# Fused attention: the rows of x and of the attention output are split on GpSimd and transposed by the DMA crossbar instead of by TensorE

## Chip, cores and metric
One core of one Trainium2 chip runs the whole program. The metric is the device time of one execution in microseconds (us), the median of several runs. Engines: PE is TensorE, DVE is VectorE, ACT is ScalarE, POOL is GpSimd, SP is SyncE, whose only task here is to issue DMAs.

## What is computed
A residual block of attention with 16 query heads over one shared key and value head. x is (2, 2048, 512) in fp32; the bias is (16, 2048, 2048), 268 MB, of which the causal half is read.

```
xn   = layernorm(x, g_in)
q    = (xn @ Wq) split into 16 heads of 64, * 64 ** -0.5
k, v = the two halves of xn @ Wkv        # one head each, shared by all query heads
k, v = with one learned key and value (cond) put in front
sim  = q @ k.T + bias[head]              # causal, and masked by a row of flags
out  = softmax(sim) @ v                  # heads side by side: 1024 columns
x    = x + layernorm(out @ Wo, g_out)
```

## The kernel before
**Tiles and turns.** The rows of both batch entries are worked in 16 tiles t = 0 to 15 of 128 rows (P = 128). Tile t attends to t + 1 blocks of 128 keys, in G = 1 to 4 groups of up to four blocks, so a late tile costs more than an early one. A tile has 16 heads x 2 batch entries = 32 steps, in four turns of eight steps (four heads). Turns 2 and 3 of each tile are written out ("peeled"); turn 1 is a hardware loop of one or two passes.

**One group.** PE makes the scores (L624, L626). DVE adds the bias and keeps a running minimum (`add_bias`, L1068). ACT takes the exponential (L758). PE transposes up to four 128x128 blocks against an identity (`turn_p`, L637). ACT copies them out of PSUM as the fp16 high half (L714), DVE makes the low half (L866), and PE multiplies both by v (L654 to L658). DVE adds the bias of a group `AHEAD + scored(t)` groups (7, 9, 11 or 13 for G = 1 to 4) ahead of the group that PE finishes. Precision is kept by writing every number as a sum of two fp16 halves.

**Bias.** SP loads one row of heads at a time (`load_bias`, L345). There are four slots of the buffer for t up to 7, and two from t = 8 on, so the load of head h waits until head h - 4 or h - 2 is added. GpSimd then masks the diagonal block of each head (`edge`, L426), and DVE's addition waits for it. The first four, three or two edges of the next turn (G = 1, 2, above) are issued right behind the end of a turn (`null_shifts`, L439), the others at the start of the next GpSimd turn.

**Units beside.** Work that belongs to the tile before or after is put between the groups of turns 2 and 3, at places from the list `BESIDE`, spread evenly. For tile t + 1: x (transposes of normalised x, L570), q 0 to 7, k, v (L559). For tile t - 1: att 0 to 3 (transposes of the attention output, L602) and out 0 to 3 (the product with Wo, L559). Each of these passes through one of the four PSUM slots that `turn_p` uses too: PE fills it, ACT takes the high half (L714), DVE the low half (L866). PE, ACT and DVE all carry out this order as it is written.

**GpSimd.** `normalise(t, it)` turns a turn's sums into the attention output: it ends with L475, and waits in between for a reciprocal that DVE makes. `normalise(t - 1, 3)` is done after turn 0 of tile t. `rows_out(t - 2)` (L482, L485: the last multiply and the residual) stands ahead of turn 2. `x_std` (L408, L409) makes the deviation of x of the next tile; `norm_x` (L990, DVE) applies it at the start of turn 2.

**SP's order in tile t** is: bias loads of turn 0 and the load of the next xin, bias loads of turns 1 and 2, those of turn 3, then the store of tile t - 2, the load of the residual of t - 1. One queue carries all this. The copy of q into qb goes out on ACT's queue.

At the start DVE finds the largest weights (`weight_maxes`), normalises x of tile 0, and GpSimd reduces the maxima over the partitions (L497); all scales and the split of the weights follow from that. At the end the last tile has no next one: `EPILOGUE`, the units att and out, runs by itself, while GpSimd still makes the rows of tile 14.

## Time and profile before
| | |
|---|---|
| time, median of 3 runs | 2059.78 us (2054.49 to 2060.59) |
| span of the profiled execution, which is the only time the profile gives for it | 2058.2 us |
| PE busy | 1873.7 us, 91% |
| DVE busy | 1791.7 us, 87% |
| ACT busy | 1534.4 us, 75% |
| POOL busy | 464.5 us, 23% |
| mean granted PE clock | 0.977 of full |
| moved by DMA | 184.31 MB, 90 GB/s |
| DVE waited for a masked bias (L426), in total | 43.9 us |

The span runs from the first to the last instruction. "Busy" is time in which an engine executed. In the views below a group of instructions has its count behind an x, the busy time and the mean duration of one, and then how long the engine stood idle just before it and which instruction ended that. All times in the timelines are from the start of the span.

### The profile page before, as it was taken

The numbers are of one execution on the slowest core, as the hardware profiler recorded it, in microseconds if no ns is written. First come the engines' busy times: TensorE is split into PE (matmuls) and PEld (weight loads), VectorE is DVE, ScalarE is ACT, GpSimd is POOL, SyncE is SP. The second block draws the span as 40 slices with busy tenths as digits, with TensorE's granted clock in tenths as the row PEclk, the third lists the DMA queues.
The fourth block names the chain that finished last, engine by engine and source line by source line (L and its number), as shares of the span: only waits on it lengthen the run. The fifth ranks groups of instructions, "written<-read, shape, count | busy, mean of one in ns | idle before, by whom it ended". The sixth has DMA issues, their size and how long they took to land. (4 is left out here: it accounts for less than half of the span.)

```text
span 2058.2 us, 67281 instructions
## 1 busy us (share of the span) xinstructions
PE 1873.7 (91%) x24000; PEld 1517.3 (74%) x24000; DVE 1791.7 (87%) x4608; ACT 1534.4 (75%) x3597; POOL 464.5 (23%) x879
## 2 busy tenths in 40 slices
PE   1478989899999989999999999999999999999997
PEld 0367767777787777877878778777877877787776
DVE  6577787888888979899899899899899899989995
ACT  1376676767777768788798797788788778878874
POOL 3043452322232213122112122112112112101213
PEclk9679999999999999999999999999999999999998
DMA  3022322232232222222222322322222222322220
GB/s 119 21 55 72 92 92 69 80 91 91 88 102 87 93 68 91 92 93 103 95 95 96 97 94 98 104 94 95 91 103 96 86 108 96 108 83 104 103 104 32
DMA packets 54365, 184.31 MB, mean 90 GB/s; under 512 B 5857, under 2 KB 12513, under 8 KB 51042
## 3 DMA queue, kind: packets, MB, share of 16 engines
q1 hardware_dynamic: 52112, 172.25, 24.9%
q10 hardware_dynamic: 2002, 8.73, 2.1%
q8 instruction: 156, 2.56, 0.5%
q14 instruction: 95, 0.78, 0.1%
HBM read 164.18 MB, written 8.39 MB: 84 GB/s over the span
## 5 line engine op out<-in xcount | busy, mean ns | idle before, releaser
L714 ACT ACTIVATE pth<-tp 128x512 f16<-128x512 f32 (+3 forms) x1280 | 674.5, 532 | 146.9 <-PE tp L637 136.7
L866 DVE SCALAR_TENSOR_TENSOR ptl<-tp,pth 128x512 f16<-128x512 f32 (+3 forms) x1280 | 773.4, 605 | 8.4 <-ACT pth L714 7.4
L637 PE MATMUL tp<-ident,ps 128*128 128x128 f32 x4352 | 726.9, 283 | 17.5 <-ACT ps L758 14.1
L758 ACT ACTIVATE ps<-ps,rowmin 128x1024 f32<-128x1024 f32 (+7 forms) x768 | 687.8, 896 | 25.3 <-DVE rowmin L1068 25.3
L654 PE MATMUL op<-v,pth 128*128 128x64 f16 x4352 | 517.6, 193 | 12.9 <-DVE ptl L866 12.5
L658 PE MATMUL op<-v,ptl 128*128 128x64 f16 x4352 | 514.4, 193 | 0.0
L656 PE MATMUL op<-v,pth 128*128 128x64 f16 x4352 | 513.5, 193 | 0.0
L624 PE MATMUL sp<-k,qa 128*128 128x512 f16 (+3 forms) x1280 | 452.2, 353 | 63.2 <-DVE rowmin L1068 55.1
L637 PEld LDWEIGHTS tp<-ident,ps 128*128 128x128 f32 x4352 | 477.6, 142 | 37.8 <-ACT ps L758 15.7
L1068 DVE CUSTOM_DVE_ANT_0 ps<-sp,bs,rowmin 128x512 f32<-128x512 f32 (+3 forms) x768 | 492.8, 642 | 5.3 <-PE sp L626 1.5
L654 PEld LDWEIGHTS op<-v,pth 128*128 128x128 f16 x4352 | 406.8, 99 | 121.3 <-DVE ptl L866 16.8
L656 PEld LDWEIGHTS op<-v,pth 128*128 128x128 f16 x4352 | 396.1, 98 | 110.5 <-issue 1.1
L626 PE MATMUL sp<-k,qb 65*128 65x512 f16 (+3 forms) x1280 | 452.3, 354 | 0.0
L1068 DVE CUSTOM_DVE_ANT_0 ps<-sp,bs,start 128x512 f32<-128x512 f32 (+3 forms) x512 | 354.5, 693 | 65.9 <-POOL bs L426 43.9
L658 PEld LDWEIGHTS op<-v,ptl 128*128 128x128 f16 x4352 | 392.3, 98 | 0.0
L624 PEld LDWEIGHTS sp<-k,qa 128*128 (+1 forms) x1280 | 126.9, 99 | 128.4 <-DVE rowmin L1068 65.9
L426 POOL TENSOR_SCALAR_AFFINE_SELECT bs<-bs 128x128 f32<-128x128 f32 x256 | 74.0, 301 | 545.9 <-DMA bs<-in_fside_16xSxS 545.5
L439 POOL TENSOR_TENSOR pn<-rowmin,nsn 128x8 f32<-128x8 f32 x64 | 13.0, 204 | 750.7 <-DVE rowmin L1068 736.7
L559 PE MATMUL tp<-xth,wqh 128*128 128x256 f16 x512 | 143.4, 280 | 27.0 <-DVE wql L866 19.7
L714 ACT ACTIVATE qa<-tp 64x256 f16<-64x256 f32 x256 | 97.0, 379 | 76.8 <-PE tp L559 74.3
L866 DVE SCALAR_TENSOR_TENSOR qa<-tp,qa 64x256 f16<-64x256 f32 x256 | 108.2, 423 | 50.3 <-ACT qa L714 46.0
L758 ACT ACTIVATION_READ_ACCUMULATOR ps<-ps,rowmin (+1 forms) x768 | 150.3, 196 | 0.0
(117 smaller groups left out, 2327.1 us busy)
## 6 DMA issues: line engine op xcount, KB each, us to landing
bs<-in_fside_16xSxS SPq DMA_DIRECT2D x16, 1024.0 KB, 4.8
bs<-in_fside_16xSxS SPq DMA_DIRECT2D x16, 960.0 KB, 4.6
bs<-in_fside_16xSxS SPq DMA_DIRECT2D x16, 896.0 KB, 4.4
bs<-in_fside_16xSxS SPq DMA_DIRECT2D x16, 832.0 KB, 4.3
bs<-in_fside_16xSxS SPq DMA_DIRECT2D x16, 768.0 KB, 4.2
bs<-in_fside_16xSxS SPq DMA_DIRECT2D x16, 704.0 KB, 4.0
bs<-in_fside_16xSxS SPq DMA_DIRECT2D x16, 640.0 KB, 3.9
bs<-in_fside_16xSxS SPq DMA_DIRECT2D x16, 576.0 KB, 4.0
```

The costliest lines, as they stand in the source:

```text
L426: nc.gpsimd.affine_select(out=d, in_=d, pattern=[[-1, P]], compare_op=ALU.is_ge, fill=far, base=0, channel_multiplier=1).then_inc(bias_rea ...
L559: ins = nc.tensor.matmul(dst, a, m, start=i == 0, stop=i == len(pairs) - 1, skip_group_check=True)
L624: nc.tensor.matmul(dst, qa[:, t % 2, h, j % 2, :], k1[:, j % 2, a:e], start=True, stop=False, skip_group_check=True)
L626: nc.tensor.matmul(dst, qb[0:DH + 1, t % 2, h, j % 2, :], k2[0:DH + 1, j % 2, a:e], start=False, stop=True, skip_group_check=True).then_in ...
L637: ins = nc.tensor.transpose(tp[:, slot_of(t, it, f), i * P:(i + 1) * P], ps[:, j % 4, kb * P:(kb + 1) * P], ident[:, :])
L654: nc.tensor.matmul(dst, pth[:, f % 4, a], v[:, kb, j % 2, 0, :], start=kb == 0, stop=False, skip_group_check=True)
L656: nc.tensor.matmul(dst, pth[:, f % 4, a], v[:, kb, j % 2, 1, :], start=False, stop=False, skip_group_check=True)
L658: ins = nc.tensor.matmul(dst, ptl[:, f % 4, a], v[:, kb, j % 2, 0, :], start=False, stop=kb == t, skip_group_check=True)
L714: return nc.scalar.activation(dst, src, ACT.Copy, scale=scale)
L758: nc.scalar.activation(ps[:, j % 4, a:e], ps[:, j % 4, a:e], ACT.Exp, bias=rowmin[:, j, G - 1:G], scale=-1.0, accum_out=rsum[:, t % 2, c, ...
L866: return nc.vector.scalar_tensor_tensor(out=dst, in0=src, scalar=scale, in1=hi_half, op0=ALU.mult, op1=ALU.subtract)
L1068: nc.vector.tensor_tensor_reduce(ps[:, j % 4, a:e], sp[:, f % 2, 0:e - a], bias_row(t, j // 2, a, e), -1.0, least, ALU.add, ALU.min, rowmi ...
```

## The change
x and att no longer pass through PE and PSUM. GpSimd makes the two fp16 halves of normalised x (`split_x`: one copy, one subtraction over 128 x 1024) and of the attention output (`split_att`: the same once for each batch entry). SP then issues DMAs that transpose each half from one place of the on-chip memory to another (`turn_x`: four of 128 x 512; `turn_att`: four of 128 x 1024). The units x and att are gone from PE, ACT and DVE; the order of the others is new. `rows_out(t - 2)` moves from ahead of turn 2 to behind turn 0, and the store of those rows moves ahead of `turn_att`. For the last tile ACT and DVE make the halves.

```diff
-        BESIDE = [("x", 0), ("x", 1), ("att", 0), ("att", 1), ("q", 0), ("q", 1), ("att", 2), ("q", 2), ("att", 3),
-                  ("q", 3), ("out", 0), ("q", 4), ("q", 5), ("out", 1), ("q", 6), ("q", 7), ("out", 2), ("k", 0),
-                  ("v", 0), ("out", 3)]
+        BESIDE = [("out", 0), ("out", 1), ("out", 2), ("q", 0), ("q", 1), ("q", 2), ("q", 3), ("q", 4), ("q", 5),
+                  ("out", 3), ("q", 6), ("q", 7), ("k", 0), ("v", 0)]
...
@@ SP
+            def turn_x(t):
+                eng.wait_ge(xsplit_ready, t + 1)
+                if t > 0:
+                    eng.wait_ge(unit_full, number[t - 1, "v", 0] + 1)
+                for b in range(B):
+                    eng.dma_start_transpose(xth[:, :, b, :], xh[:, b, :]).then_inc(xt_in, 16)
+                    eng.dma_start_transpose(xtl[:, :, b, :], xl[:, b, :]).then_inc(xt_in, 16)
+            def turn_att(t):
+                if t > 0:
+                    eng.wait_ge(unit_full, number[t - 1, "out", 3] + 1)
+                for b in range(B):
+                    eng.wait_ge(att_high, B * t + b + 1)
+                    eng.dma_start_transpose(ath[:, b, :, :], ah[:, b, :]).then_inc(att_in[b], 16)
+                    eng.wait_ge(att_low, B * t + b + 1)
+                    eng.dma_start_transpose(atl[:, b, :, :], al[:, b, :]).then_inc(att_in[b], 16)
+            turn_x(0)
...
-                    eng.wait_ge(unit_full, number[t, "x", B - 1] + 1)
+                    eng.wait_ge(xsplit_ready, t + 1)
...
-                with eng.Fori(1, TURNS - 1) as it:
-                    for k in range(4):
-                        load_bias(t, it, k)
-
-                for k in range(bias_slots(t)):
-                    load_bias(t, TURNS - 1, k)
+                for k in range(4):
+                    load_bias(t, 1, k)
                 if t > 1:
                     eng.wait_ge(y_ready, B * (t - 1))
                     store(t - 2)
+                if t > 0:
+                    turn_att(t - 1)
+                for k in range(bias_slots(t)):
+                    load_bias(t, 2, k)
+                if t + 1 < QT:
+                    turn_x(t + 1)
+                for k in range(bias_slots(t), 4):
+                    load_bias(t, 2, k)
+                for k in range(bias_slots(t)):
+                    load_bias(t, TURNS - 1, k)
...
             load_residual(QT - 1)
+            turn_att(QT - 1)
@@ GpSimd
+            def split_x(t):
+                eng.wait_ge(xn_ready, B * (t + 1))
+                if t > 0:
+                    eng.wait_ge(xt_in, 64 * t)
+                link(nc.gpsimd.tensor_copy(xh[:, :, :], xin[:, :, :]))
+                nc.gpsimd.tensor_tensor(xl[:, :, :], xin[:, :, :], xh[:, :, :], ALU.subtract).then_inc(xsplit_ready, 1)
+            def split_att(t):
+                eng.wait_ge(att_ready, TURNS * (t + 1))
+                for b in range(B):
+                    rows = att[:, t % 2, b, :, :].rearrange("p h d -> p (h d)")
+                    if t > 0:
+                        eng.wait_ge(att_in[b], 32 * t)
+                    stand(eng, pool_passed)
+                    nc.gpsimd.tensor_copy(ah[:, b, :], rows).then_inc(att_high, 1)
+                    eng.wait_ge(att_high, B * t + b + 1)
+                    stand(eng, pool_passed)
+                    nc.gpsimd.tensor_tensor(al[:, b, :], rows, ah[:, b, :], ALU.subtract).then_inc(att_low, 1)
...
             x_std(0)
+            split_x(0)
...
                     normalise(t - 1, TURNS - 1)
+                    split_att(t - 1)
+                if t > 1:
+                    rows_out(t - 2)
                 if t + 1 < QT:
                     x_std(t + 1)
                 with eng.Fori(1, TURNS - PEELED) as it:
                     turn(it)
                     normalise(t, it - 1)
-                if t > 1:
-                    rows_out(t - 2)
+                if t + 1 < QT:
+                    split_x(t + 1)
@@ PE: the branches "x" and "att" of other() go, and
-                        eng.wait_ge(unit_free, number[t, "x", B - 1] + 1)
+                        eng.wait_ge(xt_in, 64 * (t + 1))
...
-                    eng.wait_ge(unit_free, number[t, "att", 2 * b + 1] + 1)
+                    if i % 2 == 0:
+                        eng.wait_ge(att_in[b], 32 * (t + 1))
@@ ACT (DVE does the low half in the same way, of al)
+                if t > 1:
+                    eng.wait_ge(att_low, B * (t - 1))
...
+            eng.wait_ge(att_ready, TURNS * QT)
+            for b in range(B):
+                eng.wait_ge(att_in[b], 32 * (QT - 1))
+                high(ah[:, b, :], att[:, (QT - 1) % 2, b, :, :].rearrange("p h d -> p (h d)")).then_inc(att_high, 1)
```

## Rows read from the trace of the kernel before
**Rows 1.** The page's first line.
```profile
span 2058.2 us, 67281 instructions
```
**Rows 2.** Windows: stretch, length, busy of PE, PEld, DVE, ACT, POOL, clock, DMA.
```profile
780.00:806.00 26.00, 25.25 (x349) 19.50 (x350) 25.56 (x77) 23.63 (x64) 6.35 (x15) 1.00 0.26 91
1429.00:1482.00 53.00, 52.42 (x673) 43.84 (x673) 43.44 (x118) 36.98 (x85) 5.44 (x12) 1.00 0.31 97
```
**Rows 3.** Groups by shape: what the removed units cost on PE and DVE.
```profile
L602 PE MATMUL tp<-ident,att 128*128 128x128 f32 x256 | 42.5, 294 | 4.4 <-POOL att L475 4.4
L570 PE MATMUL tp<-ident,xin 128*128 128x128 f32 x128 | 22.0, 304 | 51.3 <-DVE xin L990 51.3
L866 DVE SCALAR_TENSOR_TENSOR atl<-tp,ath 128x512 f16<-128x512 f32 x64 | 43.6, 682 | 6.9 <-ACT ath L714 6.7
L866 DVE SCALAR_TENSOR_TENSOR xtl<-tp,xth 128x512 f16<-128x512 f32 x32 | 21.6, 681 | 2.3 <-ACT xth L714 2.0
```
**Rows 4.** Groups by shape, GpSimd.
```profile
L426 POOL TENSOR_SCALAR_AFFINE_SELECT bs<-bs 128x128 f32<-128x128 f32 x256 | 74.0, 301 | 545.9 <-DMA bs<-in_fside_16xSxS 545.5
L482 POOL TENSOR_TENSOR y<-y,gout 128x512 f32<-128x512 f32 x30 | 38.8, 1292 | 0.0
```
**Rows 5.** Timeline of GpSimd, tile 8: start, duration, instruction, idle before.
```profile
788.74 1.04 POOL L475 TENSOR_TENSOR att<-att,den 128x512 f32<-128x512 f32 x1 [0.20 <-POOL att L471]
...
791.09 0.29 POOL L426 TENSOR_SCALAR_AFFINE_SELECT bs<-bs 128x128 f32<-128x128 f32 x1 [0.19 <-DMA bs<-in_fside_16xSxS]
```
**Rows 6.** Timeline of DVE, tile 8.
```profile
793.86 0.74 DVE L1068 CUSTOM_DVE_ANT_0 ps<-sp,bs,start 128x512 f32<-128x512 f32 x1
...
818.10 1.97 DVE L990 TENSOR_SCALAR xin<-xin,xst 128x512 f32<-128x512 f32 x2
...
821.46 0.73 DVE L1068 CUSTOM_DVE_ANT_0 ps<-sp,bs,start 128x512 f32<-128x512 f32 x1
```
**Rows 7.** Timeline of GpSimd, tile 15: ends of turns 0 and 1, the last normalisation.
```profile
1885.96 0.20 POOL L439 TENSOR_TENSOR pn<-rowmin,nsn 128x8 f32<-128x8 f32 x1 [14.40 <-DVE rowmin L1068]
...
1894.91 1.04 POOL L475 TENSOR_TENSOR att<-att,den 128x512 f32<-128x512 f32 x1 [0.20 <-POOL att L471]
...
1927.18 0.20 POOL L439 TENSOR_TENSOR pn<-rowmin,nsn 128x8 f32<-128x8 f32 x1 [15.20 <-DVE rowmin L1068]
```
**Rows 8.** Timeline of GpSimd, tile 2 (first line) and tile 4.
```profile
215.31 0.20 POOL L439 TENSOR_TENSOR pn<-rowmin,nsn 128x8 f32<-128x8 f32 x1
...
361.68 1.04 POOL L475 TENSOR_TENSOR att<-att,den 128x512 f32<-128x512 f32 x1 [2.90 <-DVE den L1049]
...
372.44 0.21 POOL L439 TENSOR_TENSOR pn<-rowmin,nsn 128x8 f32<-128x8 f32 x1 [8.36 <-DVE rowmin L1068]
```
**Rows 9.** DMA queues and issues, whole span; last line: the stretch 74 to 112 us.
```profile
q1 hardware_dynamic: 52112, 172.25, 24.9%
q10 hardware_dynamic: 2002, 8.73, 2.1%
...
bs<-in_fside_16xSxS SPq DMA_DIRECT2D x16, 576.0 KB, 4.0
...
bs<-in_fside_16xSxS SPq DMA_DIRECT2D x16, 320.0 KB, 3.1
...
q1 hardware_dynamic: 1443, 0.66, 6.3%
```
**Rows 10.** Timelines and a window of the end.
```profile
2034.77 3.65 PE L602 MATMUL tp<-ident,att 128*128 128x128 f32 x16 [4.37 <-POOL att L475]
...
2034.80:2040.50 5.70, 5.70 (x27) 4.91 (x28) 2.77 (x4) 2.39 (x4) 4.81 (x4) 0.50 0.00 0
...
2039.80 0.40 SPq L348 DMA_DIRECT2D out<-y  x1
```
**Rows 11.** Timelines of DVE and GpSimd at the start.
```profile
24.49 1.00 DVE L990 TENSOR_SCALAR xin<-xin,xst 128x512 f32<-128x512 f32 x2
24.71 0.83 POOL L497 PARTITION_ALL_REDUCE allmax<-maxes  x1 [14.94 <-DVE maxes L897]
```

More of the change, by code:

```diff
@@ L86, in cond_attention @@
         xtl = sb("xtl", [P, C, B, P], F16)
+        xh = sb("xh", [P, B, D], F16)
+        xl = sb("xl", [P, B, D], F16)
         qa = sb("qa", [P, 2, H, B, P], F16)
@@ L107, in cond_attention @@
         atl = sb("atl", [P, B, CO, P], F16)
+        ah = sb("ah", [P, B, INNER], F16)
+        al = sb("al", [P, B, INNER], F16)
         y = sb("y", [P, B, D], F32)
@@ L150, in cond_attention @@
         xn_ready = sem("xn_ready")
+        xsplit_ready = sem("xsplit_ready")
+        xt_in = sem("xt_in")
+        att_high = sem("att_high")
+        att_low = sem("att_low")
+        att_in = [sem(f"att_in{b}") for b in range(B)]
         ystd_ready = sem("ystd_ready")
@@ L219, in bias_row @@
             return bs[:, at + a:at + e]
-        BESIDE = [("x", 0), ("x", 1), ("att", 0), ("att", 1), ("q", 0), ("q", 1), ("att", 2), ("q", 2), ("att", 3),
-                  ("q", 3), ("out", 0), ("q", 4), ("q", 5), ("out", 1), ("q", 6), ("q", 7), ("out", 2), ("k", 0),
-                  ("v", 0), ("out", 3)]
-        PROLOGUE = [u for u in BESIDE if u[0] in "xqkv"]
+        BESIDE = [("out", 0), ("out", 1), ("out", 2), ("q", 0), ("q", 1), ("q", 2), ("q", 3), ("q", 4), ("q", 5),
+                  ("out", 3), ("q", 6), ("q", 7), ("k", 0), ("v", 0)]
+        PROLOGUE = [u for u in BESIDE if u[0] in "qkv"]
         EPILOGUE = [u for u in BESIDE if u not in PROLOGUE]
@@ L566, in other @@
                 unit(n)
-                if kind == "x":
-                    eng.wait_ge(xn_ready, B * t + i + 1)
-                    for c in range(C):
-                        ins = nc.tensor.transpose(dst[:, c * P:(c + 1) * P], xin[:, i, c * P:(c + 1) * P], ident[:, :])
-                elif kind == "q":
+                if kind == "q":
                     if i == 0:
-                        eng.wait_ge(unit_free, number[t, "x", B - 1] + 1)
+                        eng.wait_ge(xt_in, 64 * (t + 1))
                         if t == 0:
@@ L594, in other @@
                                         for c in range(C) for ws, xs in ((wvh, xth), (wvh, xtl), (wvl, xth))])
-                elif kind == "att":
-                    if i == 0:
-                        eng.wait_ge(att_ready, TURNS * (t + 1))
-                    rows = att[:, t % 2, :, :, :].rearrange("p b h d -> p (b h d)")
-                    for c in range(GROUP):
-                        at = (GROUP * i + c) * P
-                        ins = nc.tensor.transpose(dst[:, c * P:(c + 1) * P], rows[:, at:at + P], ident[:, :])
                 else:
                     b, cols = i // 2, slice(i % 2 * D // 2, (i % 2 + 1) * D // 2)
-                    eng.wait_ge(unit_free, number[t, "att", 2 * b + 1] + 1)
+                    if i % 2 == 0:
+                        eng.wait_ge(att_in[b], 32 * (t + 1))
                     if t == 0 and i == 0:
@@ L727, in other @@
                 eng.wait_ge(unit_full, n + 1)
-                if kind == "x":
-                    ins = high(xth[:, :, i, :], src.rearrange("p (c q) -> p c q", c=C))
-                elif kind == "q":
+                if kind == "q":
                     for odd in range(2):
@@ L737, in other @@
                     ins = high(v[:, t, :, 0, :], src[:, 0:B * P].rearrange("p (b q) -> p b q", b=B)[:, :, 0:DH])
-                elif kind == "att":
-                    c0 = GROUP * (i % 2)
-                    ins = high(ath[:, i // 2, c0:c0 + GROUP, :], src.rearrange("p (c q) -> p c q", c=GROUP))
                 else:
@@ L1017, in other @@
                 eng.wait_ge(unit_high, n + 1)
-                if kind == "x":
-                    ins = low(xtl[:, :, i, :], src.rearrange("p (c q) -> p c q", c=C), xth[:, :, i, :])
-                elif kind == "q":
+                if kind == "q":
                     for odd in range(2):
@@ L1033, in other @@
                         in1=nb[:, :].unsqueeze(1).broadcast_to([P, B, H]), op0=ALU.mult, op1=ALU.subtract)
-                elif kind == "att":
-                    c0 = GROUP * (i % 2)
-                    ins = low(atl[:, i // 2, c0:c0 + GROUP, :], src.rearrange("p (c q) -> p c q", c=GROUP),
-                              ath[:, i // 2, c0:c0 + GROUP, :])
                 else:
@@ L1129, in _ @@
             inverses(TURNS * QT)
+            eng.wait_ge(att_ready, TURNS * QT)
+            for b in range(B):
+                eng.wait_ge(att_high, B * (QT - 1) + b + 1)
+                eng.wait_ge(att_in[b], 32 * (QT - 1))
+                low(al[:, b, :], att[:, (QT - 1) % 2, b, :, :].rearrange("p h d -> p (h d)"), ah[:, b, :]
+                    ).then_inc(att_low, 1)
             for kind, i in EPILOGUE:
```

## The prediction
> **What bounds the kernel now.** The span is 2058.2 us [rows 1]; the median of the runs is 1.6 us above it, so I make the sum against the span and add 1.6 at the end. I read the table of windows first. In tile 8, between the last bias addition of turn 0 and that of turn 1, VectorE is busy 25.56 of 26 us and TensorE 25.25; while tile 12 adds the biases of turn 3 (1429 to 1482), TensorE is busy 52.42 of 53 us and VectorE 43.44 [rows 2]. So two engines are full together in turns 0 and 1, and TensorE alone in turn 3: whatever holds VectorE up in turn 1 is lost nearly whole, since neither engine has room to catch up. Then I read the groups by shape, for what goes [rows 3] and for what GpSimd's operations cost [rows 4]. Last I read GpSimd's and VectorE's timelines in the turns [rows 5 to 8], to see how late GpSimd may be. GpSimd is busy for under a quarter of the span, but it releases every head: it masks the diagonal block of the bias (L426), and VectorE can't add the bias of that head before.
>
> **What goes.** Each tile loses 2 x units and 4 attention units. TensorE's transposes are 42.5 + 22.0 = 64.5 us, VectorE's low halves 43.6 + 21.6 = 65.2 us [rows 3]; both engines that bind lose the same, so 64.5 is the gain, 4.0 us a tile. TensorE also waited 51.3 us for normalised x [rows 3], of which 25.2 before its first instruction; of the other 26 I count 10, since VectorE was busy meanwhile. Gain: 75 us (bounds 60 and 90).
>
> **What comes on GpSimd.** One split of 1024 columns is a copy and a subtraction. The subtraction is two of the 512-column operations on two tiles in SBUF of 1.29 us, less one fixed part of about 0.2: 2.4 us. The copy has no row; the nearest is the 128-column one-input operation of 0.30 us [rows 4], of which I take 0.2 as fixed and 0.1 as 128 columns, so 1024 give 1.1 us (bounds 0.6 and 2.4). With the pause of 0.2 us that GpSimd's dependent steps show [rows 7], a split is 3.7 us. x takes one a tile, the attention output two, 7.4 us. The final multiply and add of an earlier tile (four operations of 1.29, 5.2 us) move too: from ahead of turn 2 to right behind the attention split. So 12.6 us now stand between the end of the last normalisation and the next edge. This is the largest term.
>
> **The wait in turn 1.** Tile 8: normalisation ends at 789.8, x's deviation follows, and the edge of head 6 starts at 791.09 [rows 5]. VectorE begins head 6 at 793.86 [rows 6]. The edge will end at 791.4 + 12.6 = 804.0: a wait of 10.1 us. Tile 15: the normalisation ends at 1895.9, the edge will be done at 1908.8; head 6 is half-way between the two ends of turns at 1885.96 and 1927.18, at 1906.6 [rows 7]: 2.2 us. Read in this way, tiles 8 to 15 give 10.1, 9.5, 8.9, 8.4, 5.8, 5.1, 4.1 and 2.3: 54 us.
> In tiles 1 to 7 SyncE is later still. It now waits for the moved final rows, stores 512 KB, and issues four attention transposes before it loads head 8. In tile 4 the normalisation ends at 362.7: + 12.6, + 0.45 for the store, + four transposes, + 3.1 for a load of 320 KB [rows 9] and 0.3 for the edge, against VectorE's need at 372.4 [rows 8]. For one attention transpose (256 KB, 1024 lines of 256 bytes, so 64 lines on each of 16 engines) no row exists. Lower bound: in a stretch with only 512-byte packets, 1443 took 6.3% of 16 x 38 us, 26.5 ns each [rows 9]; 64 of these are 1.7 us. Upper bound: the main queue's mean packet, 24.9% of 16 x 2058 us over 52112, is 157 ns [rows 9]: 10.1 us. The 512-byte row is nearest in kind; I take 1.7 (x: 0.85). Tile 4 then waits 362.7 + 12.6 + 0.45 + 6.8 + 3.4 - 372.4 = 13.5 us. Tiles 4 to 7 together 54. In tile 2 there is no idle time ahead of GpSimd's step at 215.31 [rows 8], so VectorE is done with turn 1 by then; that step comes 1.1 us behind the normalisation: 215.3 - 1.1 + 12.6 + 0.45 + 6.8 + 3.0 - 215.6 = 21.4 us, and as much in tile 3. Tile 1 has no final rows: two splits 7.4, the last transpose 1.7, load and edge 2.8, less 1.2 of lead: 10.7. Turn 1 in all: 54 + 54 + 43 + 11 = 162 us.
> DMA: Bandwidth & Descriptors of the Trainium skill (Latency and other measured facts) gives 261 GB/s for a DMA transpose, by which this one takes 1.0 us (an estimate by that page); the sum would be about 20 us less.
>
> **The wait in turn 2.** VectorE normalises x of the next tile at the start of turn 2, in tile 8 from 818.10 to 820.07; it begins head 10 at 821.46 [rows 6]. From tile 8 on, the load of head 10 is behind SyncE's turning of x, which waits for the split. So 3.8 (split) + 3.4 (four transposes) + 4.2 (load of its size: 4.0 [rows 9]) + 0.3 = 11.7 us after the normalisation, against a need at 1.4, moved to 4.5 by the first output unit now there. Stall 7.2 us in tiles 8 to 11, about 4 in 12 to 14 (need at 8): 41. In tiles 0 to 3 the same queue delays head 12, and q 0 waits for the crossbar: 8 + 3 x 5.3 = 24. In tiles 4 to 7 q 0 is behind three output units and four groups, 12.7 us, against 8.7: hidden. Sum 65. The next load of xin waits for the split in place of a PE unit; a whole tile covers it.
>
> **The clock.** Where TensorE had stood for 4.37 us near the end, it ran at half clock (0.50) for the next 5.7 us [rows 10], 2.85 us of work lost. Some 24 of the waits above are about as long. I take 2 us each, 48 (bounds 0 and 70).
>
> **Both ends.** Start: the weights' all-reduce ran at 24.71; it now stands behind split x, which waits for the normalisation that ends at 25.49 [rows 11]: 25.5 + 3.7 = 29.2, 4.4 us later, with the scales and all weights behind it. End: the first output product follows the transposes that end at 2038.4 [rows 10]. Now SyncE reaches the transposes only after the store at 2039.80 and the residual's load [rows 10], 2040.7; these 1 MB take 5.2 us in the rings (8.73 MB took 2.1% of 16 x 2058 us in the queue that copies within the chip [rows 9], 202 GB/s), two transposes 3.4, completion about 2 (an estimate from the landing of small loads): 2051. That is 13 us. ScalarE's copy for the last tile (about 1.2 us) is covered by this.
> Nothing for the new unit order: V stood at 18/20 of its stretch, now at 13/14. Nothing for ScalarE's saved 57 us: it was busy 23.63 of 26 us [rows 2].
>
> **Sum**: 2058.2 - 75 + 162 + 65 + 48 + 4.4 + 13 = 2275.6; with 1.6, **2277 us**.
>
> **Rivals.**
> *The transposes are slow.* At 10.1 us for an attention transpose and 5 for one of x, a tile has 34 us more in the first place: tiles 1 to 7 take nearly all of it, 8 to 15 about 28 each, 454 us. The second place: 17 us x 11 = 187, and 50 in tiles 4 to 7; the end 17. Time 2277 + 708 = 2985. For it: a queue has one order, and every bias load is behind. Against: small packets here took 26.5 ns. Vector Engine: DVE Perf Modes of the Trainium skill (The three transpose paths) gives 1309 ns for a 128x128 block on the crossbar against 390 on TensorE, which speaks against this change; eight such blocks are 10.5 us, close to the upper bound from rows. No row here shows a transpose.
> *The waits are smaller.* Copy 0.6 us, subtraction at half its price, clock kept: a split is 2.0, the 12.6 become 9.2, each of 15 waits loses 3.4 and each of 11 loses 1.7, so 162 + 65 + 48 become about 111 + 46 + 0: 2277 - 118 = 2159.
> *It is faster: VectorE is far enough ahead.* The one mechanism is look-ahead. If the edges and loads that GpSimd and SyncE release late are still in time, the work counts alone: 2059.8 - 75 + 17 = 2002. It decides where the waits over 15 tiles stay under 75 - 17 = 58 us, 3.9 us a tile. For it: SyncE and GpSimd are mostly idle. Against: head 6 has only 2.5 us between its edge's end and its use [rows 5, 6], against 12.6 added.
>
> **Chances.** The forecast (2200 to 2450) 0.5; smaller waits 0.2; slow transposes or anything above 2450 0.21; faster 0.09. The range takes in the smaller waits and half of the slower side, 2100 to 2620; the forecast's own is 2200 to 2450. 0.3% (6 us) is what a measurement can tell: faster 0.09, the same 0.02, slower 0.89.
>
> **What would show it.** After: L602 and L570 gone, TensorE's busy time less by 65; VectorE's waits for the masked bias several times what they are, in turns 1 and 2; in tile 8 some 12.6 us between the last L475 and the next L426; SyncE's bias loads after the transposes; a granted clock of 0.5 behind the waits; landing of an attention transpose near 3 to 4 us. Wrong if VectorE's waits for the edge stay under 58 us (then faster), or if a transpose holds the queue for over 5 us (then above the range).

## The result, and the profile of the changed kernel

The changed kernel takes 2272.85 us (median of 4 runs, 2271.58 to 2273.26) against 2060.19 us: a ratio of 1.104, 95% interval 1.102 to 1.105. It is slower by 213 us; the forecast was 2277. The profiled execution has a span of 2269.9 us, 211.7 more than [rows 1].

Lines have moved: the edge's mask, L426 before, is L482; the bias addition L1068 is L1112; the high and low halves L714 and L866 are L763 and L916; the first score product L624 is L673, projections L559 are L619, and the last step of the normalisation L475 is L531.

First the page, its totals and the queues.
```profile
span 2269.9 us, 66108 instructions
...
PE 1877.3 (83%) x23616; PEld 1507.8 (66%) x23616; DVE 1729.4 (76%) x4514; ACT 1487.9 (66%) x3503; POOL 608.5 (27%) x971
...
q1 hardware_dynamic: 154512, 197.43, 28.2%
```
PE's span less its busy time is 392.6 us, against 184.5 before. Its busy time did not fall: 1873.7 before less the 64.5 of transposes [rows 3] would be 1809.2, and it is 1877.3, since more of it is at half clock: the mean granted clock of the execution is 0.927, against 0.977 before. The queue that had 52112 packets [rows 9] has 154512, for 25 MB more, so the added packets are some 246 bytes each. That alone says nothing of the time.

The chain of waits says where to look (who waited at which line for whom: total us, times, longest), then SyncE's own queue:
```profile
DVE ps L1112 <- POOL bs L482: 285.7, 67, 21.8
PE sp L673 <- DVE rowmin L1112: 241.4, 88, 21.6
```
```profile
SPq L365 <- POOL xl L456: 292.7, 16, 21.4
SPq L356 <- POOL y L541: 203.3, 15, 43.5
```
VectorE stood 285.7 us for masked bias rows; before it was 43.9 us in 44 waits. TensorE stood behind it. SyncE stood 292.7 us for the split of x and 203.3 us for the final pass over the output rows, and what is behind either in its queue stood too. Taking each wait of at least 1 us from VectorE's timeline, by place: in turn 1 of the tiles 1 to 14 it waits 11.0, 21.8, 21.8, 8.5, 8.0, 8.0, 7.2, 8.6, 8.3, 8.0, 7.2, 4.6, 3.8 and 3.0 us, and in the tiles 4 to 7 once more at the end of the turn, 5.6, 5.8, 4.7 and 5.4: 151 us in all. In turn 2 it waits 6.4, 7.1 and 8.6 in the tiles 1 to 3, and 11.3, 11.1, 11.4, 11.6, 9.4, 9.5 and 10.4 in the tiles 8 to 14: 97 us.

Tile 8 shows how turn 1's wait comes about. GpSimd's timeline from the end of the normalisation to the next edge (start, duration; it answers to [rows 5]), and VectorE's in the same tile, its wait in turn 1 and that in turn 2:
```profile
895.30 1.04 POOL L531 TENSOR_TENSOR att<-att,den 128x512 f32<-128x512 f32 x1 [0.26 <-DVE den L1093]
896.54 1.04 POOL L466 CAST ah<-att 128x1024 f16<-128x1024 f32 x1 [0.20 <-POOL att L531]
897.76 2.13 POOL L469 TENSOR_TENSOR al<-att,ah 128x1024 f16<-128x1024 f32 x1 [0.18 <-POOL ah L466]
...
907.04 1.26 POOL L541 TENSOR_TENSOR y<-y,xres 128x512 f32<-128x512 f32 x1
...
909.37 0.54 POOL L482 TENSOR_SCALAR_AFFINE_SELECT bs<-bs 128x128 f32<-128x128 f32 x2
...
938.27 2.12 POOL L456 TENSOR_TENSOR xl<-xin,xh 128x1024 f16<-128x1024 f32 x1
949.96 0.29 POOL L482 TENSOR_SCALAR_AFFINE_SELECT bs<-bs 128x128 f32<-128x128 f32 x1 [9.56 <-DMA bs<-in_fside_16xSxS]
```
```profile
909.85 0.75 DVE L1112 CUSTOM_DVE_ANT_0 ps<-sp,bs,start 128x512 f32<-128x512 f32 x1 [8.60 <-POOL bs L482]
...
950.42 0.75 DVE L1112 CUSTOM_DVE_ANT_0 ps<-sp,bs,start 128x512 f32<-128x512 f32 x1 [11.26 <-POOL bs L482]
```
From the end of L531 (896.34) to the edge (909.37) there are 13.0 us, where [rows 5] have 1.3. In turn 2 the order of SyncE's queue is the cause. Its timeline of the same stretch:
```profile
917.00 6.96 SPq L353 DMA_DIRECT2D bs<-in_fside_16xSxS  x2
940.42 1.51 SPq L365 DMA_TRANSPOSE xth<-xh  x1
...
944.60 1.27 SPq L366 DMA_TRANSPOSE xtl<-xl  x1
945.91 1.05 SPq L353 DMA_DIRECT2D bs<-in_fside_16xSxS  x2
```
The two loads at 945.91 had nothing to wait for but their place: the split that GpSimd ends at 940.39, and 5.4 us of transposes. The DMA view gives the transposes from issue to landing (median us):
```profile
xth<-xh SPq DMA_TRANSPOSE x32, 2.5
...
ath<-ah SPq DMA_TRANSPOSE x32, 3.5
```
The windows view behind a long wait, twice, and away from one (length, busy of PE, PEld, DVE, ACT, POOL, then granted clock, DMA share and GB/s):
```profile
266.00:275.00 9.00, 8.54 (x91) 6.94 (x92) 7.70 (x24) 6.41 (x21) 4.62 (x8) 0.72 0.13 33
950.50:959.50 9.00, 8.26 (x67) 6.46 (x68) 5.97 (x17) 1.46 (x5) 0.29 (x1) 0.63 0.01 4
1000.00:1030.00 30.00, 27.00 (x382) 20.63 (x381) 28.86 (x82) 24.11 (x63) 6.39 (x14) 1.00 0.34 114
```
Part of the 9 us behind a wait is at the lower level, 1.2 GHz; the third stretch is wholly at 2.4.

Last the two ends, from the timelines of GpSimd (start) and of SyncE and TensorE (end), answering to [rows 11] and [rows 10]:
```profile
27.32 2.12 POOL L456 TENSOR_TENSOR xl<-xin,xh 128x1024 f16<-128x1024 f32 x1
35.02 0.44 POOL L554 PARTITION_ALL_REDUCE allmax<-maxes  x1 [5.59 <-issue]
```
```profile
2243.36 1.77 SPq L374 DMA_TRANSPOSE ath<-ah  x1
2245.17 2.18 SPq L376 DMA_TRANSPOSE atl<-al  x1
```
```profile
2249.51 0.37 PE L619 MATMUL tp<-woh,ath 128*128 128x256 f16 x1 [18.49 <-DMA atl<-al]
```
The all-reduce starts at 35.02 and not at 24.71 [rows 11], and the first weight product 10.4 us later than before. At the end TensorE stands 18.5 us for transposed attention output, where it had stood 4.4 for the output itself [rows 10].

### The profile page after: what moved, and what is told of

Read it like the earlier page. It is cut to its first block and busy times, and to the rows that moved or that the text cites. A ratio compares the mean times of both kernels' runs of the same rounds, so it can differ in the third digit from the quotient of the medians.

```text
span 2269.9 us, 66108 instructions
## 1 busy us (share of the span) xinstructions
PE 1877.3 (83%) x23616; PEld 1507.8 (66%) x23616; DVE 1729.4 (76%) x4514; ACT 1487.9 (66%) x3503; POOL 608.5 (27%) x971
## 3 DMA queue, kind: packets, MB, share of 16 engines
q1 hardware_dynamic: 154512, 197.43, 28.2%
## 5 line engine op out<-in xcount | busy, mean ns | idle before, releaser
L763 ACT ACTIVATE pth<-tp 128x512 f16<-128x512 f32 (+3 forms) x1280 | 672.5, 531 | 342.0 <-PE tp L686 331.5
L916 DVE SCALAR_TENSOR_TENSOR ptl<-tp,pth 128x512 f16<-128x512 f32 (+3 forms) x1280 | 775.0, 606 | 8.4 <-ACT pth L763 7.5
L686 PE MATMUL tp<-ident,ps 128*128 128x128 f32 x4352 | 748.6, 289 | 13.1 <-ACT ps L802 11.5
L802 ACT ACTIVATE ps<-ps,rowmin 128x1024 f32<-128x1024 f32 (+7 forms) x768 | 687.0, 895 | 76.4 <-DVE rowmin L1112 76.4
L673 PE MATMUL sp<-k,qa 128*128 128x512 f16 (+3 forms) x1280 | 465.5, 364 | 254.9 <-DVE rowmin L1112 241.4
L1112 DVE CUSTOM_DVE_ANT_0 ps<-sp,bs,start 128x512 f32<-128x512 f32 (+3 forms) x512 | 355.4, 694 | 328.3 <-POOL bs L482 285.7
L703 PE MATMUL op<-v,pth 128*128 128x64 f16 x4352 | 532.6, 196 | 12.3 <-DVE ptl L916 11.9
L707 PE MATMUL op<-v,ptl 128*128 128x64 f16 x4352 | 527.8, 195 | 0.0
L705 PE MATMUL op<-v,pth 128*128 128x64 f16 x4352 | 527.1, 195 | 0.0
L686 PEld LDWEIGHTS tp<-ident,ps 128*128 128x128 f32 x4352 | 488.8, 145 | 29.4 <-ACT ps L802 11.0
L703 PEld LDWEIGHTS op<-v,pth 128*128 128x128 f16 x4352 | 416.5, 100 | 130.1 <-DVE ptl L916 17.2
L1112 DVE CUSTOM_DVE_ANT_0 ps<-sp,bs,rowmin 128x512 f32<-128x512 f32 (+3 forms) x768 | 493.9, 643 | 10.2 <-PE sp L675 6.6
L705 PEld LDWEIGHTS op<-v,pth 128*128 128x128 f16 x4352 | 406.0, 100 | 118.6 <-issue 13.1
L675 PE MATMUL sp<-k,qb 65*128 65x512 f16 (+3 forms) x1280 | 466.1, 364 | 0.0
L707 PEld LDWEIGHTS op<-v,ptl 128*128 128x128 f16 x4352 | 401.1, 99 | 0.0
L673 PEld LDWEIGHTS sp<-k,qa 128*128 (+1 forms) x1280 | 129.9, 101 | 317.3 <-DVE rowmin L1112 163.1
L482 POOL TENSOR_SCALAR_AFFINE_SELECT bs<-bs 128x128 f32<-128x128 f32 x256 | 72.5, 292 | 566.6 <-DMA bs<-in_fside_16xSxS 566.5
L619 PE MATMUL tp<-xth,wqh 128*128 128x256 f16 x512 | 143.1, 279 | 85.2 <-DVE wql L916 57.2
L763 ACT ACTIVATE qa<-tp 64x256 f16<-64x256 f32 x256 | 96.8, 378 | 105.5 <-PE tp L619 103.2
L916 DVE SCALAR_TENSOR_TENSOR qa<-tp,qa 64x256 f16<-64x256 f32 x256 | 108.3, 423 | 64.3 <-ACT qa L763 61.1
L619 PE MATMUL tp<-woh,ath 128*128 128x256 f16 x512 | 141.0, 275 | 18.5 <-DMA atl<-al 18.5
```

What stands on the lines that cost most here:

```text
L482: nc.gpsimd.affine_select(out=d, in_=d, pattern=[[-1, P]], compare_op=ALU.is_ge, fill=far, base=0, channel_multiplier=1).then_inc(bias_rea ...
L619: ins = nc.tensor.matmul(dst, a, m, start=i == 0, stop=i == len(pairs) - 1, skip_group_check=True)
L673: nc.tensor.matmul(dst, qa[:, t % 2, h, j % 2, :], k1[:, j % 2, a:e], start=True, stop=False, skip_group_check=True)
L675: nc.tensor.matmul(dst, qb[0:DH + 1, t % 2, h, j % 2, :], k2[0:DH + 1, j % 2, a:e], start=False, stop=True, skip_group_check=True).then_in ...
L686: ins = nc.tensor.transpose(tp[:, slot_of(t, it, f), i * P:(i + 1) * P], ps[:, j % 4, kb * P:(kb + 1) * P], ident[:, :])
L703: nc.tensor.matmul(dst, pth[:, f % 4, a], v[:, kb, j % 2, 0, :], start=kb == 0, stop=False, skip_group_check=True)
```

## The experiments

Each is an edit of the changed kernel. Times are medians of 4 runs, and ratios are to the kernel before.

**1. x's transposes behind all loads of turn 2.**
```
-                for k in range(bias_slots(t)):
+                for k in range(4):
                     load_bias(t, 2, k)
                 if t + 1 < QT:
                     turn_x(t + 1)
-                for k in range(bias_slots(t), 4):
-                    load_bias(t, 2, k)
```


> SyncE issues the four transposes of x behind all four bias loads of the turn's slots, not between them; nothing else is changed. Theory (queue order): in the tiles 8 to 14 the late loads stand behind SyncE's wait for GpSimd's split of x and 5 us of transposes, and the vector engine waits 9.4 to 11.6 us a tile for the edge fed by them, 75 us over seven tiles. They should vanish, and some of the half-clock stretches with them: about 2195, 2185 to 2210. Rival (the transposes slow the transfers beside them, wherever they are issued): the waits stay, 2265 to 2275. A part of it: the waits move to the place where the transposed x is first wanted, 2225 to 2250.


Measured: 2204.8 us, ratio 1.070 (1.068 to 1.072), 68 us less. In the chain of waits of this kernel (L480 is the edge here):
```profile
DVE ps L1110 <- POOL bs L480: 222.2, 66, 21.8
```
By VectorE's timeline the waits of turn 2 in the tiles 8 to 14 shrink from 9.4 to 11.6 us to at most 1.9; those of turn 1 and of the tiles 1 to 3 stand as they were. So about 70 of the 213 us are the place of four transposes in a queue, and of the wait for the split ahead of them; the rival, that the transposes slow their neighbours wherever they are, falls for this wait.

**2. Plain transfers in place of the transposes.**
```
-  eng.dma_start_transpose(ath[:, b, :, :], ah[:, b, :])
+  eng.dma_start(ath[:, b, :, :], ah[:, b, :].rearrange("p (c q) -> p c q", c=CO))
```
and the same for the other three kinds.


> All four kinds of crossbar transposes become plain transfers of the same tiles and bytes from SBUF to SBUF, in the same places of the same queue. They leave out the transposing itself, so the products work on rows that are not transposed. Theory (the added GpSimd work and the order of SyncE's queue cost the time, the transposes only their 1.2 to 1.5 us of issue on SyncE): at most 5 us a tile comes back where loads stand behind them, 35 us in the tiles 8 to 14, and 3 to 6 at the end: 2230 to 2250. Rival (the crossbar itself is the price): more than 80 us comes back, below 2190. Rival (it is all hidden but the waits for GpSimd): 2265 to 2275.


Measured: 2220.1 us, ratio 1.078 (1.077 to 1.080): 53 us less, 10 beyond the lower end of what the theory gave and 30 short of the rival's bound. The edge waits are 239.2 us: 46 less.

**3. Less of the attention output's subtraction.**
```
+  w = INNER if t == 0 else 8
-  nc.gpsimd.tensor_tensor(al[:, b, :], rows, ah[:, b, :], ALU.subtract)
+  nc.gpsimd.tensor_tensor(al[:, b, 0:w], rows[:, 0:w], ah[:, b, 0:w], ALU.subtract)
```


> GpSimd's subtraction that makes the low half of the attention output works on 8 of 1024 columns from the second tile on, so most of the low halves keep the first tile's values; everything else, the transposes too, stays. It takes 2.1 us twice a tile off GpSimd ahead of the next edge. Theory (the vector engine waits for edges behind GpSimd's added work, one for one): 4.2 us less of wait in each of the tiles 1 to 13 that waited so long, 51 to 58 us, and less half clock: 2205 to 2220. Rival (the waits are for transfers queued behind the transposes, or for the softmax's own chain): 2260 to 2275.


Measured: 2218.6 us, ratio 1.078 (1.076 to 1.080), 54 us less. By VectorE's timeline the wait of turn 1 is 5.1, 4.6, 4.2 and 3.4 us in the tiles 8 to 11, where it was 8.6, 8.3, 8.0 and 7.2, and below 1 in the tiles 12 to 14, where it was 4.6, 3.8 and 3.0. GpSimd does 3.9 us less ahead of the edge (a subtraction of 8 columns takes 0.20 us, of 1024 2.13), and VectorE waits 3.5 to 3.8 less.

**4. Both ends.** The first split goes behind the power L559, and the last attention transposes ahead of the last wait for rows, the store and the residual's load.
```
             x_std(0)
-            split_x(0)
...
+            split_x(0)
...
+            turn_att(QT - 1)
             eng.wait_ge(y_ready, B * (QT - 1))
             store(QT - 2)
             load_residual(QT - 1)
-            turn_att(QT - 1)
```


> Two moves at the ends alone: GpSimd splits the first x behind the power that the weights wait for, not ahead of the all-reduces; and SyncE issues the last attention output's transposes ahead of the last store and the residual load. Theory: at the start 10 us more than before stood ahead of the first weight product (3.3 of them the split, the rest a gap in which the all-reduce waits to be issued behind it), and they come back if the gap belongs to the order, 8 to 10 us; at the end the wait for the last-but-one rows and 0.6 us of issue go, 3 to 6 us. Together 2256 to 2262. Rival (the gap is the all-reduce's own and not the split's): only 4 and 3 come back, 2264 to 2267.


Measured: 2257.9 us, ratio 1.097 (1.093 to 1.100), 15 us less, as the theory had it. The timeline of GpSimd at the start:
```profile
24.50 0.83 POOL L553 PARTITION_ALL_REDUCE allmax<-maxes  x1 [14.73 <-DVE maxes L947]
32.16 0.59 POOL L558 TENSOR_TENSOR sc<-sc,powers 128x1 f32<-128x1 f32 x1 [6.84 <-issue]
```
The split follows at 32.73. The 10 us of the start are all a matter of order: no gap of 5.6 us is seen ahead of the all-reduce once the split is not ahead of it. Whether it is really gone or lies within the 14.73 us in which GpSimd waits for VectorE, this run does not tell. At the end TensorE's wait is 10.1 us in place of 18.5.

**5. Hardly any split.** The first experiment, and besides, for all four instructions of the splits:
```
+                w = D if t == 0 else 8
-                link(nc.gpsimd.tensor_copy(xh[:, :, :], xin[:, :, :]))
+                link(nc.gpsimd.tensor_copy(xh[:, :, 0:w], xin[:, :, 0:w]))
```


> As the first experiment (x transposed behind the four loads), and besides GpSimd's four split instructions a tile work on 8 columns from the second tile on, so that nearly all of both splits is left out; the transposes, the waits between GpSimd and SyncE, and the final pass over the output rows where the change put it stay. Theory: some 6.4 of the 12 us that stand ahead of the edge in turn 1 go, 11 tiles by 6.4 and 11 us in the tiles 12 to 14 (their whole wait), 82, and 3 of the x split in the tiles 1 to 3, 9, with some of the half clock: 2205 less 91 or a little more, 2095 to 2120. The 5.6 us a tile of the output rows' final pass remain. Rival (the time is with the transposes and the semaphores between queues, not with the splits' own arithmetic): 2150 or more.


Measured: 2116.0 us, ratio 1.028 (1.026 to 1.030), 89 us below the first experiment; the edge waits fall by as much:
```profile
DVE ps L1112 <- POOL bs L482: 131.6, 56, 16.3
```
In the timeline of tile 8 there are still 7.5 us between the normalisation's end at 852.10 and the edge, 5.2 of them the final pass.
```profile
851.06 1.04 POOL L531 TENSOR_TENSOR att<-att,den 128x512 f32<-128x512 f32 x1 [0.29 <-DVE den L1093]
...
859.63 0.29 POOL L482 TENSOR_SCALAR_AFFINE_SELECT bs<-bs 128x128 f32<-128x128 f32 x1
```

**6 and 7. x alone.** The attention output's units come back as in the kernel before, with the final pass behind turn 1 and its store behind the turn's loads; x is split and turned as in the change, behind the loads, the first split behind the power.
```
-        BESIDE = [("out", 0), ("out", 1), ("out", 2), ("q", 0), ...
+        BESIDE = [("att", 0), ("att", 1), ("q", 0), ("q", 1), ("att", 2), ("q", 2), ("att", 3), ...
```


> One half of the change: x alone is split on GpSimd and transposed by the crossbar; the attention output goes through PE and PSUM as in the kernel before, and the output rows' final pass and store stand where they stood. The transposes of x are issued behind the turn's loads, and the first split stands behind the power. Theory: a third of the gain (8 of 24 transposes a tile), 25 us; against it 3.3 us ahead of the edge of turn 2 where the tiles have little slack, 7 us each in the tiles 1 to 3 and 1 to 3 in those behind: 2050 to 2070, about the time before. Rival (any split on GpSimd costs its whole length in every tile, 16 by 3.3 plus the wait for the transpose): 2080 or more.

> As the sixth, and in the tiles 8 to 14 GpSimd splits x between the third and the fourth edge of turn 2, where it waits for transfers, and not ahead of that turn's edges. Theory: what the split still costs in those tiles goes, 10 to 20 us of the sixth's time: 2040 to 2055, faster than before. Rival (the split was hidden there already): the same as the sixth within 3 us.


Measured: 2174.0 us, ratio 1.056 (1.054 to 1.058), and for the second, with the split between edges, 2178.5 us, ratio 1.058 (1.056 to 1.060). Both miss by over 100 us. The chains of waits of the first and the second name what had been left out:
```profile
PE tp L614 <- DMA xtl<-xl: 106.3, 15, 15.2
```
```profile
PE tp L617 <- DMA xtl<-xl: 117.7, 15, 15.2
```
The edge waits are at 41.9 us, as before. But the first product with x is the third unit of turn 2 in this order, and TensorE stands there for the crossbar in each of the tiles 0 to 14. In the sixth it stands 11.2 and 10.1 us in the tiles 0 and 1, and 15.2 and 15.0 in 2 and 3, where the final pass over the output rows, 5.2 us, is done ahead of the split: the place of GpSimd's work counts here too. The changed kernel has three output units ahead of it, and this wait is 20.7 us in all. I had costed a part of the change by the queue and the split, and not by the place of its first reader.

**9. x alone, read later.** The sixth, with
```
-        BESIDE = [("att", 0), ("att", 1), ("q", 0), ("q", 1), ("att", 2), ("q", 2), ("att", 3), ...
+        BESIDE = [("att", 0), ("att", 1), ("att", 2), ("att", 3), ("q", 0), ("q", 1), ("q", 2), ...
```


> The sixth experiment again (x alone through GpSimd and the crossbar) with another order of the units of products: the four units of the attention output come first, and the first unit that reads the transposed x is the fifth of 18, not the third. In the sixth PE stood 106 us, 15 times, at its first product with x, for the transposed low half. Theory (the transposed x comes some 10 us into turn 2, and whoever wants it earlier waits): those waits go nearly all: 2055 to 2075. Rival (the transfers of x stand further back in the queue than that, and the wait only moves with the unit): 2130 to 2175.


Measured: 2122.5 us, ratio 1.031 (1.029 to 1.032): 52 us better, and still 47 beyond what was expected.
```profile
PE tp L614 <- DMA xtl<-xl: 52.6, 8, 11.1
...
DVE ps L1115 <- POOL bs L478: 76.4, 43, 13.8
```
Half of the wait is left, and in the tiles 1 to 3 waits of 9.2, 13.8 and 12.5 us for an edge are seen which TensorE's stop had covered: there the split of x stands ahead of turn 2's edges, and in the tiles 2 and 3 the final pass ahead of the split. 2058.2 less 25 for x's third of the gain, plus 52.6 and 76.4 - 43.9, is 2118; the span is 2121.4. This does not prove that the edge waits are the rest. By TensorE's own time, idle grew by 56.7 us, hardly more than its 52.6 for x, and busy time is 28.5 us above 1873.7 less the 22.0 of x's transposes. The run does not tell the edge waits from the clock.

**10. The first and the second together**, by the edits of both.


> The first experiment (x transposed behind the four loads) with all transposes replaced by plain transfers of the same tiles, so the transposing is left out. If the crossbar transposes cost only what stands behind them in SyncE's queue, then with the loads already ahead of them hardly anything is left to gain: 2192 to 2205 against 2205. If they slow the other transfers or the engines, some of the 52 us that the second experiment brought come in addition: below 2180.


Measured: 2163.7 us, ratio 1.051 (1.049 to 1.053). That is 41 us below the first experiment, which I had expected only if the crossbar disturbs others. The timelines of SyncE show another reason. In tile 4, the changed kernel, then this one:
```profile
447.77 1.55 SPq L374 DMA_TRANSPOSE ath<-ah  x1
...
453.70 2.02 SPq L353 DMA_DIRECT2D bs<-in_fside_16xSxS  x4
```
```profile
430.99 0.49 SPq L374 DMA_DIRECT2D ath<-ah  x1
...
433.72 2.42 SPq L353 DMA_DIRECT2D bs<-in_fside_16xSxS  x4
```
From the first attention transfer to the loads 5.9 us are 2.7. The first experiment had moved only x's transposes behind loads; the attention output's still stood ahead of turn 2's first. The second waits of the tiles 4 to 7 fall from 5.8, 5.4, 5.0 and 5.0 us to 2.6, 2.1 and twice below 1, and the sum of the edge waits from 222.2 to 188.3. So at these places it is the transposes' issue time in one queue again, more than I had allowed. That they disturb others is not excluded by this run alone; the eighth experiment, below, keeps them all and has nearly no edge wait.

**11. The final pass back behind turn 1.** The first experiment, and besides:
```
                     split_att(t - 1)
-                if t > 1:
-                    rows_out(t - 2)
...
                 with eng.Fori(1, TURNS - PEELED) as it:
                     turn(it)
+                    if t > 1:
+                        rows_out(t - 2)
```
with the store behind the first loads of turn 2.


> The first experiment, and the final pass over the output rows (four GpSimd instructions, 5.2 us) goes back behind turn 1, where the kernel before had it at about the same place; its store follows the turn's first loads. Theory (each us of GpSimd work ahead of turn 1's edge is a us of wait): the tiles 2 to 14 give back 5.2 us each or their whole wait, 55 to 60 us, less up to 15 that come back as waits in turn 2: 2145 to 2165. Rival (the pass is bought by no one, as it only fills a pause): 2195 or more.


Measured: 2146.8 us, ratio 1.043 (1.040 to 1.045), 58 us less than the first experiment. The tiles 8 to 12 wait 3.5, 3.3, 2.9, 2.0 and under 1 us in turn 1, 5 less each in 8 to 11. The edge waits in all fell by 94 us, and the time by 58 only; where the rest went is not settled.

**8. Everything kept, in another order.** The same arithmetic and the same transposes. GpSimd, where it waits for transfers, works between edges; SyncE issues loads ahead of transposes; the ends as above.
```
+                    between = {2: [lambda: split_att(t - 1, (0,))],
+                               3: [lambda: split_att(t - 1, (1,)), lambda: rows_out(t - 2)]}
+                turn(1, between)
...
+                    between = {2: [lambda: split_x(t + 1)]}
```


> The whole change, with the same arithmetic and the same transposes, put into another order: GpSimd splits the attention output between two edges of turn 1 (tiles 4 and on) or behind them, the final pass over the output rows likewise, and x behind the third edge of turn 2 (tiles 8 to 14); SyncE issues the turn's loads ahead of each group of transposes; both ends as in the fourth experiment. Theory (the added work costs only by the place in which it stands ahead of an edge or a load): from 2190 (first and fourth experiment together) most of the 143 us of waits in turn 1 go, some 100, and 15 to 20 us of half clock: 2060 to 2095. If the gain of 75 us were all to come out, it would end below 2058. Rival (GpSimd or the transfers have no room for the work in any order): above 2130.


Measured: 2045.5 us, ratio 0.993 (0.992 to 0.995): below the kernel before, and 15 below my range. The timeline of GpSimd, tile 8 (the edge is L487, the split of the attention output L471 and L474):
```profile
801.72 1.04 POOL L536 TENSOR_TENSOR att<-att,den 128x512 f32<-128x512 f32 x1 [0.20 <-POOL att L532]
...
803.86 0.29 POOL L487 TENSOR_SCALAR_AFFINE_SELECT bs<-bs 128x128 f32<-128x128 f32 x1
804.10 1.04 POOL L471 CAST ah<-att 128x1024 f16<-128x1024 f32 x1
805.33 2.14 POOL L474 TENSOR_TENSOR al<-att,ah 128x1024 f16<-128x1024 f32 x1 [0.19 <-POOL ah L471]
810.10 0.30 POOL L487 TENSOR_SCALAR_AFFINE_SELECT bs<-bs 128x128 f32<-128x128 f32 x1 [2.63 <-DMA bs<-in_fside_16xSxS]
```
The edge comes 1.1 us behind the normalisation, and the split lies where GpSimd waits for a transfer anyway. Edge waits are 49.6 us in all.

**12. And the output units first**, since the eighth still stood 26.4 us for transposed x.
```
-        BESIDE = [("out", 0), ("out", 1), ("out", 2), ("q", 0), ("q", 1), ...
+        BESIDE = [("out", 0), ("out", 1), ("out", 2), ("out", 3), ("q", 0), ...
```


> The eighth experiment with one thing moved: the fourth unit of the output projection comes ahead of the eight query units, so that the first product which reads the transposed x is the fifth of 14 units beside the groups, not the fourth. In the eighth PE stood 26.4 us, six times in the tiles 0 to 4, at that product for the transposed low half of x; a unit's place is some 4 us in the short tiles. Theory: 8 to 16 us of these waits go, and nothing else changes: 2030 to 2040 against 2045.5. Rival (the later query units press the scores that need them at the next tile's start, or the fourth output unit now waits for its own transposes): 2045 or more.


Measured: 2029.1 us, ratio 0.985 (0.984 to 0.987). The wait it was meant for:
```profile
PE tp L638 <- DMA xtl<-xl: 14.3, 3, 11.1
```
That is 12.1 us less of this wait, in the range expected, and 16 us less of time, 1 us below the range. It is the fastest version found, 30 us below the kernel before, with the crossbar and GpSimd's splits all in it.

## Why the prediction came out close, and where it did not

A ledger for the profiled executions, in us. "By the waits" is 2058.2 - 75, plus the edge waits over 43.9, plus TensorE's waits for transposed x, plus those for the attention output over 4.4, plus the start's 10.4 where the split stands ahead of the all-reduce (else 0.7).

| kernel | edge waits | x | att | by the waits | span | PE busy | PE idle |
|---|---|---|---|---|---|---|---|
| before | 43.9 | 0 | 4.4 | | 2058.2 | 1873.7 | 184.5 |
| changed | 285.7 | 20.7 | 18.5 | 2270 | 2269.9 | 1877.3 | 392.6 |
| x behind loads | 222.2 | 22.1 | 18.6 | 2208 | 2203.6 | 1859.8 | 343.8 |
| plain copies | 239.2 | 11.5 | 18.3 | 2214 | 2217.5 | 1863.0 | 354.5 |
| short subtraction | 237.8 | 21.1 | 18.6 | 2223 | 2214.9 | 1870.2 | 344.7 |
| both ends | 288.8 | 21.0 | 10.1 | 2256 | 2255.2 | 1872.5 | 382.7 |
| hardly any split | 131.6 | 8.5 | 18.8 | 2104 | 2114.6 | 1841.7 | 272.9 |
| first and second | 188.3 | 9.9 | 18.3 | 2162 | 2161.2 | 1847.1 | 314.1 |
| final pass back | 128.5 | 23.2 | 18.6 | 2116 | 2146.8 | 1858.3 | 288.5 |
| all moved | 49.6 | 26.4 | 13.3 | 2025 | 2044.8 | 1836.8 | 208.0 |
| output units first | 52.2 | 14.3 | 12.4 | 2015 | 2027.5 | 1830.2 | 197.3 |

**What was right.** The mechanism of the main term and its size. Turn 1 was given 162 us and took 151: the tiles 4 to 7 54 (53 measured), 2 and 3 21.4 each (21.8), tile 1 10.7 (11.0), and 8 to 15 54 (43.5, and 1.0 in tile 15). Three experiments take parts of GpSimd's work from ahead of the edge, and the wait falls nearly one for one. A split was given 3.7 us and takes 3.3 (1.04 + 2.13 and the pause), so 11.7 us were added ahead of the edge in tile 8, for 12.6 forecast. The look-ahead rival would have needed edge waits under 58 us, and they grew by 242.

**Turn 2, mis-sized: 41 us for the tiles 8 to 14, and 75 measured.** Two sizes in it were off. The four transposes of x were given 3.4 us by their bytes; they hold SyncE for 5.4, and the edge began 9.6 us behind the split's end (940.39 to 949.96), where the prediction had 7.6. And I had VectorE need the row 4.5 us behind x's normalisation, 8 in the tiles 12 to 14; in tile 8 it stood from 2.0 us on (950.42 - 11.26 - 937.15, where GpSimd begins to split the normalised x). The new output units ahead gave no cover, and three of the late tiles waited 9.4 to 10.4 us for 4 expected. In the tiles 0 to 3 it had 24 us, and measured are 22 at edges and 18 at the first product of x (11.1 in tile 0, then 2.4, 2.3 and 2.6).

**The clock, counted on top: 48 us, for which the ledger has no room.** The half clock is there, and larger: PE is busy 68 us more than 1809. But the ledger closes for the changed kernel at 2270 without any clock term. Idle PE grew by 208 us only, where the waits and ends by this count grew by 287: TensorE is still at work, at half clock, while VectorE waits or catches up, and 208 and 68 together are 276. I read the 2 us for each wait as a loss behind it; by this account most of it lies within the same delay. That is argued and not shown: no run has the gain or the clock by itself, and the ledger fixes only the one less the other. Without the 48 the sum would have been 2229. That 2277 was so close is in part luck: 48, and 11 too much in turn 1, stand against 34 and 16 too little in turn 2, 6 at the start and 1 at the end.

Where TensorE itself stands, the clock does come on top. In the sixth experiment the same ledger, with 25 us of gain, gives 2138 for a span of 2172.2, and in the seventh 2150 for 2176.2. In the sixth TensorE's idle time grew by 104.0 us, as much as its waits for x less 2.0 at edges, and its busy time is 32.0 us above 1873.7 - 22.0. The window behind its wait of 15.0 us in tile 3 has it busy for all of 6 us at nearly the lower level:
```profile
340.00:346.00 6.00, 6.00 (x37) 4.38 (x38) 2.21 (x5) 2.06 (x5) 0.59 (x2) 0.53 0.78 166
```
So the prediction's step from the row at the end, where TensorE had stood too, to waits of VectorE is the one that the changed kernel does not bear out.

**The start, mis-sized: 4.4 us, and 10.4 measured.** The split itself was right. Missed was a gap of 5.6 us between its end and the all-reduce; the fourth experiment shows that it goes with the order. **The end**: 13 us, and 14 by TensorE's wait, but not by the steps given. From the end of the last normalisation (L475 before, L531 after) to the first output product the forecast had 16.4 us (2034.6 to 2051), and there are 14.3 (2235.25 to 2249.51). SyncE came to the first transpose 8.1 us behind it for 6.1 forecast, and from there to the product it was 6.2 us (2243.36 to 2249.51) for 10.3. **The gain**, 75 us, has no run of its own: it is what makes the ledger close within 11 us in seven of the ten kernels with the whole change (it leaves 31 us open for the final pass put back, 20 and 13 for the last two). With all else in the ledger taken as right, the ten give gains from 44 to 83 us.

**The transposes** were the widest unknown: 1.7 us from the 512-byte row against 10.1. Held against that, an attention transpose mostly occupies SyncE's queue for 1.3 to 1.6 us, once for 4.2, and lands in 3.5. So the slow rival at 2985 is out. VectorE: DVE Perf Modes of the Trainium skill (The three transpose paths) has 1309 ns for a 128x128 block on the crossbar, by which eight blocks would be 10.5 us, as an estimate; here eight land 3.5 us after their issue, and the measurement decides. DMA: Bandwidth & Descriptors of the Trainium skill (Latency and other measured facts) has 261 GB/s for a DMA transpose with a non-contiguous middle dimension, 1.0 us for these 256 KB as an estimate: that is below even the 1.34 us of issue. What the transposes cost this kernel is neither figure: it is the time for which they, and SyncE's wait ahead of them, hold up the loads behind.

## What to carry to other kernels

Ask of each moved operation what stands behind it on its engine and in its queue, and not how busy the engine is: GpSimd was busy for 27% of the span and the main queue's transfers for 28%, and between them they cost VectorE 242 us. The same work, put between edges and behind loads, turned a kernel 10% slower into one 1.5% faster. For a transfer that takes the place of an engine's work, look at three places: what it stands ahead of, what it waits for, and where its first reader stands. And don't add a clock term to waits of another engine unless a row shows that the two are apart; where TensorE itself had stood, in the sixth experiment, it did come on top.

## What the runs showed of the hardware that I had not expected

- A crossbar transpose holds the queue that issues it: mostly 1.2 to 1.3 us for x's (128 x 512) and 1.3 to 1.6 us for 128 x 1024, at most 2.3 and 4.2 in the changed kernel. A plain transfer of the same tile took 0.5 to 0.8 us, and landed hardly sooner (3.0 and 3.2 us against 3.5 and 3.4).
- With GpSimd arithmetic right ahead of it, the all-reduce began 5.6 us after that ended, with no wait that the profile shows; where GpSimd had waited for VectorE for 14.7 us no such gap is seen. Behind the all-reduce stand 6.95 us more in the changed kernel and 6.84 in the fourth experiment.
- Two GpSimd operations on two tiles in SBUF took 2.23 and 2.24 us and not 1.26 while VectorE made the last low half from two SBUF tiles. Timeline of GpSimd, then of VectorE, at the end of the changed kernel:
```profile
2235.21 1.26 POOL L538 TENSOR_TENSOR y<-y,gout 128x512 f32<-128x512 f32 x1
2236.55 2.23 POOL L541 TENSOR_TENSOR y<-y,xres 128x512 f32<-128x512 f32 x1
```
```profile
2236.43 3.43 DVE L916 SCALAR_TENSOR_TENSOR al<-att,ah 128x1024 f16<-128x1024 f32 x2 [4.66 <-ACT ah L763]
```
